# One transposition for the maxima of 12 heads, wider gate products, and three instruction streams merged in a new order

## The diff under test

The maxima of the three strips go to rows 16, 17 and 18 of one strip, so one transposition a sequence and layer replaces three, and the key rows carry -1 in row 16, 17 or 18, by strip. The gate's product of the high parts takes the high and low halves of the weights as eight columns, and VectorE adds the two halves, so four matmuls for a sequence replace five. On GpSimd the reciprocal roots of layer 1 are taken in two instructions, the one for `nx` first. The feed-forward stream is split in two, "up" (U) and "down" (D), the steps "peak" and "prob" are split as well, and the three streams are merged in a new order on each engine; all three still run the attention one group ahead. Constants, semaphore counts and views follow.

```diff
@@ -39,35 +39,39 @@
         steps += [("gather", L, 0)] if L == 0 else []
         steps += [("stats", L, 0), ("norm", L, 0), ("turn", L, 0)] + ([("keep", L, 0)] if L else [])
         steps += [("qk", L, i) for i in range(3)] + [("v", L, i) for i in range(2)]
-        steps += [("peak", L, t) for t in range(T + 1)]
         for t in range(T + 1):
-            steps += [("prob", L, t)] + ([("ctx", L, t - 1)] if t else [])
+            steps += ([("peak", L, t)] if t < T else []) + ([("less", L, t - 1)] if t else [])
+        for t in range(T + 1):
+            steps += ([("prob", L, t)] if t < T else []) + ([("pv", L, t - 1), ("ctx", L, t - 1)] if t else [])
         steps += [("back", L, 0)] + [("out", L, i) for i in range(2)]
     return steps + [("hand", 1, 0)]
 
 
-def ffn_steps():
-    steps = [("up", 0, m) for m in range(MH)] + [("down", 0, t) for t in range(T)]
-    steps += [("stats", 0, 0), ("norm", 0, 0), ("turn", 0, 0), ("up", 1, 0), ("gate", 0, 0), ("up", 1, 1), ("rank", 0, 0),
-              ("up", 1, 2), ("share", 0, 0)] + [("up", 1, m) for m in range(3, MH)]
-    for b in range(1, NB):
-        for m in range(MH):
-            steps += [("up", b + 1, m)] if b + 1 < NB else []
-            steps += [("down", b, m)] if m < T else []
-            steps += [("sum", 0, m)] if b == 1 and m < NEXP else []
-            steps += [("total", 0, m - 1)] if b == NB - 1 and 0 < m <= T else []
+def up_steps():
+    steps = [("up", 0, m) for m in range(MH)] + [("stats", 0, 0), ("norm", 0, 0), ("turn", 0, 0)]
+    steps += [("up", 1, 0), ("gate", 0, 0), ("up", 1, 1), ("rank", 0, 0), ("up", 1, 2), ("share", 0, 0)]
+    steps += [("up", 1, m) for m in range(3, MH)]
+    return steps + [("up", b, m) for b in range(2, NB) for m in range(MH)]
+
+
+def down_steps():
+    steps = []
+    for b in range(NB):
+        for t in range(T):
+            steps += [("down", b, t)] + ([("sum", 0, t)] if b == 1 else []) + ([("total", 0, t)] if b == NB - 1 else [])
     return steps
 
 
 ATT = attention_steps()
-FFN = ffn_steps()
-
-
-PE_ORDER = "FAFFFFFFAFAFAFAFAAAFFAFFFFAFFFAFAFFAFFAAFFAFFAAFAFAFAFFAFAFAFAAFFAFAAAFAAAFAAFAFAFFFAFAFFAAFFAFAAFAAFAFAFAFAFFFAAFFFA"
-ACT_ORDER = "FAFAFFFFFFFFAFAFAAFAFFAAFFFAFAFAFFFFAAAAFAAFFAFFFAFFAAFAFFAFFFAAAAAFAAFAAFAFAFFFFFAAAFAFAFAAAFFAFAAFAAAFFAAFFAFAFFFFF"
-DVE_ORDER = "FAFFFAFFFFAFAFFFAFAAFFAAFFAFAFAAAFFFFFAAAFFFAFAFFFFAAFFAAFAFFAAAFAAAFFAAFAAAFFAFAAFFFFAFFAAFAAFAFAFAFFAAFAFFAFAFAFAFF"
-POOL_ORDER = "AFFFFFAAAAFFFAFAAAFAFFFAAAFAFFAAFAFAAFAFAAFAFAFFAFAAFFAFAFAFAFFAFFFFFAFFAFAFFAAFFFFAAAAAFAFFFAAFFFFFAAFFAAAFAFFAFAFFF"
-assert all(o.count("A") == len(ATT) and o.count("F") == len(FFN) for o in (PE_ORDER, ACT_ORDER, DVE_ORDER, POOL_ORDER))
+UPS = up_steps()
+DOWNS = down_steps()
+AHEAD = 0
+PE_ORDER = "UUUUUUADDAUAADDAAAAUUAUUUUUAUUUAAUUAADAAUUADADUDAADAAAUDAAAUADAUAUAUADADUAADAUAAAAUAAUUADADAADAAUADAADUAAUAAADAAAUADADDDADADDDAAA"
+ACT_ORDER = "UUAAAUUUDDUUDAADDUAUAUDAUDAUAUDUDAUAAAUAUAUDADUDUUAADDAAADAUUDADAUADUAAAAUAUAAADAAUAAUAAAUUAAAUAAAAAUDADADADDUADAADAAAAAUUAADDAAA"
+DVE_ORDER = "AUAAUDDUUDADUUUUAAUAAUUAUUUAUUUAAAUADADAUADUAAUAUADUAAAUADADUAAADAAADADAAAAADAAUAUUAUDADAAUDUAAADAAAADAAAAADAADAUDDDUADUUADDDAUAA"
+POOL_ORDER = "AUUUAADADUAAAAADAAUADAUAUDAAAUAAADAADADUDAADADUAUADUAADDADAAAAUUUDUUUUUADDDAUAAAAAADDUAAUUAAADAUAADUAAAADAAADAUUAUDAAAUUUUDUUAAUD"
+assert all(o.count("A") == len(ATT) and o.count("U") == len(UPS) and o.count("D") == len(DOWNS)
+           for o in (PE_ORDER, ACT_ORDER, DVE_ORDER, POOL_ORDER))
...
-                self.hi = sb(name + "_hi", [P, cols], F32R)
-                self.lo = sb(name + "_lo", [P, cols], F32R)
+                self.both = sb(name + "_both", [P, 2 * cols], F32R)
+                self.hi, self.lo = self.both[:, 0:cols], self.both[:, cols:2 * cols]
...
-        top = sb("top", [P, 2, C, P])
+        top = sb("top", [P, 2, P])
...
-        def drive(eng, attention, feed_forward, order):
-
-            for step in ATT:
-                attention(0, *step)
-
-            def both(g_att, g_ffn):
-                a, f = iter(ATT), iter(FFN)
+        def drive(attention, feed_forward, order):
+
+            a = iter([(g,) + step for g in range(groups) for step in ATT])
+            u = iter([(g,) + step for g in range(groups) for step in UPS])
+            d = iter([(g,) + step for g in range(groups) for step in DOWNS])
+            for _ in range(len(ATT) + AHEAD):
+                attention(*next(a))
+            for _ in range(groups):
                 for c in order:
-                    if c == "A":
-                        attention(g_att, *next(a))
-                    else:
-                        feed_forward(g_ffn, *next(f))
-
-            for g in range(1, groups):
-                both(g, g - 1)
-            for step in FFN:
-                feed_forward(groups - 1, *step)
+                    step = next({"A": a, "U": u, "D": d}[c], None)
+                    if step is not None:
+                        (attention if c == "A" else feed_forward)(*step)
...
-                        pool.wait_ge(nx_ready, count(nx_ready, g, 1))
-                        apart(pool, g)
-                        pool.tensor_scalar(a_ve[:, 0, :], a_mv[:, :, 1], EPS, None, ALU.add)
-                        pool.tensor_scalar(a_ve[:, 1, :], a_mv[:, :, 1], 1.0 + EPS, EPS * EPS, ALU.mult,
-                                           ALU.add).then_inc(ve_ready, 1)
-                        pool.wait_ge(ve_ready, count(ve_ready, g, 2))
-                        pool.tensor_tensor(out=a_rs[:, :, :], in0=a_ve[:, :, :], in1=mhalf[:, :, :],
-                                           op=ALU.pow).then_inc(rstd_ready, 1)
+                        for part, mul, add in ((1, 1.0 + EPS, EPS * EPS), (0, 1.0, EPS)):
+                            if part == 0:
+                                pool.wait_ge(nx_ready, count(nx_ready, g, 1))
+                            apart(pool, g)
+                            pool.tensor_scalar(a_ve[:, part, :], a_mv[:, :, 1], mul, add, ALU.mult, ALU.add).then_inc(ve_ready, 1)
+                            pool.wait_ge(ve_ready, count(ve_ready, g, 3 - part))
+                            pool.tensor_tensor(out=a_rs[:, part, :], in0=a_ve[:, part, :], in1=mhalf[:, part, :],
+                                               op=ALU.pow).then_inc(rstd_ready, 1)
...
-                    if i < T:
-                        n = T * L + i
-                        dve.wait_ge(s_done, count(s_done, g, n + 1))
-                        if any_yet(topt_done, g, n - 1):
-                            dve.wait_ge(topt_done, count(topt_done, g, n - 1))
-                        dve.tensor_reduce(top[:, i % 2, :, :].rearrange("p c (j r) -> p j c r", j=J)[:, :, :, D],
-                                          A[:, :, 0:CW].rearrange("p j (c n) -> p j c n", c=C),
-                                          AX.X, ALU.max).then_inc(top_out, 1)
-                    if i > 0:
-                        n = T * L + i - 1
-                        dve.wait_ge(topt_done, count(topt_done, g, n + 1))
-                        mine = q[:, :, (i - 1) * P:i * P]
-                        dve.tensor_tensor(out=mine, in0=OB[:, 0:CW].rearrange("p (c n) -> p c n", c=C), in1=mine,
-                                          op=ALU.add).then_inc(q_less, 1)
-                elif step == "prob" and i > 0:
-                    n = T * L + i - 1
+                    n = T * L + i
+                    dve.wait_ge(s_done, count(s_done, g, n + 1))
+                    if any_yet(topt_done, g, n - 1):
+                        dve.wait_ge(topt_done, count(topt_done, g, n - 1))
+                    dve.tensor_reduce(top[:, i % 2, :].rearrange("p (j r) -> p j r", j=J)[:, :, D:D + C],
+                                      A[:, :, 0:CW].rearrange("p j (c n) -> p j c n", c=C),
+                                      AX.X, ALU.max).then_inc(top_out, 1)
+                elif step == "less":
+                    dve.wait_ge(topt_done, count(topt_done, g, T * L + i + 1))
+                    mine = q[:, :, i * P:(i + 1) * P]
+                    dve.tensor_tensor(out=mine, in0=OB[:, 0:P].unsqueeze(1).to_broadcast([P, C, P]), in1=mine, op=ALU.add).then_inc(q_less, 1)
+                elif step == "pv":
...
-                dve.tensor_tensor(out=lg[:, :, :], in0=DB[:, 0:T * NEXP].rearrange("p (t e) -> p t e", t=T),
-                                  in1=gb[:, :].unsqueeze(1).to_broadcast([P, T, NEXP]), op=ALU.add).then_inc(lg_ready, 1)
+                both = DB[:, 0:2 * T * NEXP].rearrange("p (t a e) -> p t a e", t=T, a=2)
+                link_gate(g, dve.tensor_tensor(out=lg[:, :, :], in0=both[:, :, 0, :],
+                                               in1=gb[:, :].unsqueeze(1).to_broadcast([P, T, NEXP]), op=ALU.add))
+                dve.tensor_tensor(out=lg[:, :, :], in0=both[:, :, 1, :], in1=lg[:, :, :], op=ALU.add).then_inc(lg_ready, 1)
...
+                elif step == "less":
+                    n = T * L + i
```

(151 more changed lines are left out.)

## The program it belongs to

```python
h = W.T[ids] * (ids != 0)                      # 192 columns
h = h + attention(layernorm(h))                # 12 heads of 16, "L=0"
y = layernorm(h)                               # the block below is "L=1" and the feed-forward part
x = y + attention(layernorm(y) * ln1_g + ln1_b)
x = x + gelu(x @ mlp_w1 + mlp_b1) @ mlp_w2 + mlp_b2      # hidden width 768
xm = layernorm(x) * ln2_g + ln2_b
gates = softmax of the 2 largest of (xm @ gate_w.T + gate_b)   # 4 experts, 2 kept
x = x + sum over e of gates[e] * (gelu(xm @ exp_w1[e] + exp_b1[e]) @ exp_w2[e] + exp_b2[e])
out = h + x
```

## Where the time went without the edit

| what | value |
|---|---|
| median of three runs | 4595.4 us |
| profiled execution, its own time | 4600.52 us |
| its span in the trace | 4598.8 us |
| TensorE busy | 4249.5 us (92%) |
| VectorE busy | 2230.3 us (48%) |
| ScalarE busy | 2055.8 us (45%) |
| GpSimd busy | 952.0 us (21%) |
| chain that ended last | TensorE 80%, VectorE 10%, issue 5%, GpSimd 4%, ScalarE 1% |
| matmuls | 38260 |

### Its profile

How to read it: one execution, slowest core, us unless ns; L and a number is a source line. 1 busy time by engine, 2 the same in 40 slices (tenths; PEclk the granted TensorE clock), 3 DMA queues, 4 the chain that set the end, 5 groups by cost and what they waited for, 6 DMA issues and landing times.

```text
span 4598.8 us, 90861 instructions
## 1 busy us (share of the span) xinstructions
PE 4249.5 (92%) x38260; PEld 3632.9 (79%) x38260; DVE 2230.3 (48%) x4846; ACT 2055.8 (45%) x2584; POOL 952.0 (21%) x855
## 2 busy tenths in 40 slices
PE   5899999999999999999999999999999999999998
PEld 4687778787778777778877787887787887788777
DVE  4444544545544545544445545445445455444451
ACT  1344454444445444444444444444454444444442
POOL 1121221221221221221211212212212212212211
PEclk8799999999999999999999999999999999999999
DMA  3000000000000000000000000000000000000000
GB/s 86 5 8 4 5 8 8 8 8 2 7 8 8 8 8 2 8 8 8 8 8 1 8 8 8 8 4 6 8 8 8 8 3 6 8 8 8 8 1 8
DMA packets 40374, 40.43 MB, mean 9 GB/s; under 512 B 12064, under 2 KB 36512, under 8 KB 39968
## 3 DMA queue, kind: packets, MB, share of 16 engines
q1 hardware_dynamic: 33824, 22.03, 1.7%
q0 software_dynamic: 6144, 12.59, 1.0%
HBM read 22.02 MB, written 12.58 MB: 8 GB/s over the span
## 4 chain that ended last, share of the span: by engine, by line
PE 80%; DVE 10%; issue 5%; POOL 4%; ACT 1%; SPq 0%; DMA 0%; DVEq 0%; POOLq 0%; ACTq 0%
PE db L1036 23%; PE u L868 6%; PE att L944 5%; PE att L969 5%; PE u L872 5%; DVE nx L648 5%; PE u L878 5%; PE u L869 5%; PE u L875 5%; PE ob L981 4%; PE ob L955 2%; PE att L900 2%; PE ob L987 2%; DVE top L708 2%; PE att L906 1%
## 5 line engine op out<-in xcount | busy, mean ns | idle before, releaser
L1036 PE MATMUL db<-w,hid 128*128 128x192 f32 x7680 | 1383.5, 330 | 39.3 <-DVE xf L766 32.0
L1036 PEld LDWEIGHTS db<-w,hid 128*128 128x128 f32 x7680 | 1247.4, 190 | 111.6 <-DVE xf L766 51.4
L564 ACT ACTIVATE hid<-u,b 128x512 f32<-128x512 f32 x960 | 648.6, 688 | 866.5 <-PE u L878 864.2
L708 DVE TENSOR_REDUCE top<-att 128x12 f32<-128x1536 f32 x256 | 450.1, 1758 | 268.7 <-PE att L944 268.7
L539 ACT ACTIVATE prob<-att 128x1536 f32<-128x1536 f32 x256 | 372.0, 1453 | 400.8 <-PE att L969 399.8
L868 PE MATMUL u<-fa,w_hi 128*128 128x512 f32 x960 | 449.8, 469 | 12.6 <-ACT fa L554 10.6
L501 POOL TENSOR_TENSOR xf<-xf,eb 128x192 f32<-128x192 f32 x128 | 75.6, 591 | 1614.7 <-DVE xf L773 1614.7
L872 PE MATMUL u<-fa,w_hi 128*128 128x512 f32 x960 | 390.1, 406 | 0.0
L878 PE MATMUL u<-fa,w_tail 128*128 128x512 f32 x960 | 387.9, 404 | 0.0
L869 PE MATMUL u<-fa,w_lo 128*128 128x512 f32 x960 | 387.1, 403 | 0.0
L875 PE MATMUL u<-fa,w_tail 128*128 128x512 f32 x960 | 385.3, 401 | 0.0
(11 more groups left out here) (188 smaller groups left out, 7205.6 us busy)
## 6 DMA issues: line engine op xcount, KB each, us to landing
out<-xf SPq DMA_DIRECT2D x128, 96.0 KB, 1.6
w<-in_exp_w SPq DMA_DIRECT2D x4, 576.0 KB, 9.7
emb<-in_table,idx POOLq DMA_INDIRECT x128
hid<-in_exp_w SPq DMA_DIRECT2D x4, 384.0 KB, 4.0
hid<-in_exp_w SPq DMA_DIRECT2D x8, 192.0 KB, 4.3
w<-in_mlp_w SPq DMA_DIRECT2D x1, 576.0 KB, 7.0
idx<-in_ids SPq DMA_DIRECT2D x32, 2.0 KB, 1.6
hid<-in_qk_w SPq DMA_DIRECT2D x2, 192.0 KB, 5.3
```

Of the source, the lines that this page charges most:

```text
L564: act.activation(hid[:, b % 2, i, :], U[u % 2][:, :], ACT.Gelu, bias=b1[:, b, i:i + 1]).then_inc(gelu_done, 1)
L708: dve.tensor_reduce(top[:, i % 2, :, :].rearrange("p c (j r) -> p j c r", j=J)[:, :, :, D], A[:, :, 0:CW].rearrange("p j (c n) -> p j c n" ...
L1036: mm = pe.matmul(dst, hid[:, b % 2, m, tok], w2[b][:, m, :], start=(m == 0), stop=(m == MH - 1))
```

## Expected

The prediction took TensorE, 92% busy, to bound the kernel: 4595 - 170 (wait) - 90 (slow stretch) - 70 (removed work) + 30 (new waits) = 4295 us. It predicted 4290 us, range 4215 to 4390 us.

## Measured

New time over old: 0.933, so faster.

The changed kernel takes 4286.97 us (median of four runs, 4285.95 to 4295.07) where the kernel before took 4594.05 us beside it: a ratio of 0.933, with a 95% interval of 0.931 to 0.935. The prediction was 4290 us. One detail of the change was not named ahead: the mask for padding tokens is one VectorE instruction a group (0.98 us) instead of four of 0.32 us. No run isolates it.

The account below looks back on a forecast made before the run.

Parts of the forecast that it names:

- one wait for the normalised rows: At the start of layer 1's attention, once a group: most of TensorE's idle time, 214.5 us in 33 waits, 6.5 us each.
- the sums beside it make the normalisation slow: GpSimd's expert-bias sums stretch VectorE's four normalisations in layer 1 to 6.76 us, against 1.25; moving them returns 5.5 us.
- the split: Layer 1's reciprocal roots on GpSimd, taken in two instructions: should give back some 0.6 us a group.
- about 1.2 us of the wait would stay a group: TensorE's wait for layer 1's normalised rows: all but about 1.2 us goes, 5.3 us x 32 = 170 us gained.
- 0.8 us less other work: TensorE, at the wait for layer 1's normalised rows, has about 0.8 us less other work, so some wait stays.
- the slow stretch: TensorE after the wait: products take 0.43 us instead of 0.23; 2.8 us a group, 90 us gained.
- the removed transpositions and gate products: Work removed from TensorE, all on the path: 56 us for transpositions, 14 us for gate products.
- new waits: Waits brought by the new order, 0.5 to 1.5 us a group: about 30 us lost in all.
- the wait for the last residual: Last residual, its transposition and the next group's first "up" products follow with nothing between; part of the 30 us lost.
- the values' bias: Held up by ranking in the new order, a new wait; part of the 30 us lost.
- the new order might make TensorE pause elsewhere: Strongest counter-case: two pauses a group elsewhere, 9.3 us each with the slow stretch, making 4860 us; slower had chance 0.05.

## Review

### Why the prediction was right, and where it was off

The main cause of the 307 us is on GpSimd. In the kernel before, the last three of four sums of expert biases stood right behind the reciprocal roots of layer 1 and ran while VectorE normalised the rows that TensorE was waiting for. Moving these sums ahead, with nothing else changed, took the kernel from 4605.15 to 4392.34 us, 213 us; one normalisation fell from 1705 to 375 ns and TensorE's wait from 214.5 to 43.8 us. Bringing the collision back into the changed kernel, by putting the sums behind the roots and joining the roots again, cost 244 us (4298.7 to 4542.46 us) and restored the wait to 215.0 us. The second cause is the removed work, two of three transpositions of the maxima and four of twenty gate products: alone it gave 84 us, by estimate some 58 us for the products themselves and the rest through the clock. Together, in the old two streams, the two gave 300 of 4605 us.

While the sums ran, a normalisation lasted 1.7 us, about as long as the GpSimd instruction beside it (1.47 and 1.80 us by turns), so four of them took as long as four GpSimd instructions. An operation of VectorE with one input in PSUM took 0.69 us with a bias sum beside it, as without:

```profile
2071.12 1.84 POOL L496 TENSOR_TENSOR eb<-eb,n 128x768 f32<-128x768 f32 x1
...
2071.44 0.69 DVE L683 TENSOR_TENSOR xa<-att,xa 128x512 fp32r<-128x512 f32 x1 [1.84 <-ACT xa L521]
```

The Trainium skill, "SBUF — State Buffer", section "Who interferes with whom", says that a VectorE instruction in a two-port mode, which a `tensor_scalar` can enter, and a GpSimd instruction exclude each other: the one issued first holds the shared ports for its whole length, and one with a single SBUF input outside these modes is spared. The trace agrees for the bias sums, with 1705 against 375 ns for the first kind and 0.69 us both ways for the second. It does not show this for every GpSimd instruction: beside the small reciprocal root (128x4, 1.04 us) the four normalisations took 1.25 us, as without it.

- **That TensorE bounds the kernel and its idle time is mostly one wait for the normalised rows**: right. That wait was 214.5 of 349.3 us of idle time, and it is 17.2 us in the changed kernel.
- **That the sums beside it make the normalisation slow, and their new place frees it**: right in the mechanism. What the prediction did not see is that the change guards the spot twice. With the sums put back behind the roots in the changed kernel, the time stayed at 4298.7 us, because the second root of 1.04 us, which the split brought, fills just the time in which the normalisation runs. Only with the sums put back and the roots joined did the wait return. The prediction counted the split for a shorter root only, 0.6 us.
- **That about 1.2 us of the wait would stay a group, and 170 us be gained**: this term was mis-sized. 197 us were gained (214.5 to 17.2), and past the program's start nothing stays. The prediction took TensorE to have 0.8 us less other work there; both traces show the same two "down" rounds and one "up" round, from 2058.07 to 2063.29 us before and from 2061.84 to 2067.10 us after. And it gave the split roots 0.6 us; they let the normalisation begin 0.94 us sooner (VectorE waited 68.1 us in total for the root before, 38.0 us after, over 32 groups). With the 5.5 us of the normalisation itself that is the whole wait. The kernel before with the split roots alone also waited only 17.0 us for these rows; with the sums moved alone, 0.83 us a group stayed.
- **That the slow stretch costs 2.8 us a group, 90 us**: too much. Behind the wait TensorE worked 4.7 us at the lower clock in the group that was looked at, with six products at 0.43 us in place of 0.23, not ten; half of 4.7 us by 32 groups is 75 us, which is also half of what TensorE's busy time at the lower level lost over the whole span (229.9 to 79.4 us). The Trainium skill, "TensorE: Matmul & The Clock Gate", section "HAM oscillation — how this bites in real kernels", describes a TensorE that waits for data and then starts slow, each time round. The trace agrees: the granted clock was 0.52 behind the wait in the kernel before, 1.00 at this place after.
- **That the removed transpositions and gate products are worth 70 us**: all of it was on the path, but the term was too large. The work removed alone gave 84 us; of the 93 us by which TensorE's busy time fell, an estimated 34 us came from less work at the lower clock (161.5 us of it, not 229.9), and only some 58 us from the products themselves.
- **That new waits cost some 30 us**: the wait for the last residual was found, 20.8 us; the ranking did not hold up the values' bias (2.5 us in all).
- **That the new order might make TensorE pause elsewhere, to 4860 us**: it did not. The order as a whole neither won nor lost: with the sums ahead and the work removed, but the old two streams and one instruction for both roots, the ratio was 0.9345 (0.9329 to 0.9361) against 0.933 (0.931 to 0.935).

That the forecast of 4290 us (its sum gave 4295 us) lies so near the 4286.97 us measured is partly luck, since the errors cancel: the wait gave 27 us more than was counted and the new waits cost 9 us less, the slow stretch gave 15 us less and the removed work 12 us less. With the measured terms the sum is 4595 - 197 - 75 - 58 + 21 = 4286 us. Two small terms that it does not hold cancel in part as well. TensorE's busy time fell by 123 us (4249.5 to 4126.5): 75 us are the clock's, and of the 58 us some 10 us were lost again in the changed kernel, which the runs do not explain. Its other waits fell by some 5 us.

### What to carry to other kernels

When an engine is slow at one place and not at another with the same instruction (1705 and 375 ns), look at what GpSimd runs beside it before looking at the instruction, and move the GpSimd work, which nobody waits for, to a place where VectorE reads PSUM (the 0.69 us above). A collision that is moved is not removed: freed from one normalisation it held up the next one, which cost nothing in one order of VectorE and most of the gain in the other. To credit a part of a change that has a second guard, take both guards away; with one away the time did not move. And look at the clock before a gain is put down to the work that was removed: of the 93 us by which TensorE's busy time fell with the work removed alone, some 34 us were work done at the higher level instead of the lower.

### What had not been expected

TensorE's clock fell with no pause right before it. With the sums moved ahead in the kernel before, and the wait for the rows down to 1 us a group, the granted clock was 0.51 from 2065.0 to 2068.0 us, the lower of the two levels, 1.2 GHz, while TensorE was busy all the time, and in all of the 5 us before; ahead of it stood twenty gate products of four columns. With sixteen gate products and fewer transpositions the clock stayed at 1.00 at this place and the mean was 0.989 instead of 0.979. Some 3 us at half speed, 1.5 us in most of 32 groups or 45 us in all, is a large part of why moving the sums alone gave 213 us and not 265 us. Whether the gate products or the transpositions ended it was not tried apart.
